# Softmax sums of the layer 3 attention: from VectorE and a spread of reciprocals to a block of ones on TensorE, whole batches on four column groups

## The edit

The row sums on VectorE, the turn and the spread of their inverses and the two ScalarE copies are gone. `weighted(k)` now handles a whole batch (four quads, all four column groups) in every second turn of the loop. Behind the weighted sums it runs the same transposed exponentials once more against a 128x32 block of ones for each head, which gives the sum of each query's row already spread over the 8 features of its head, in the second half of bank 1. VectorE takes the reciprocal of that 128x256 block from PSUM and multiplies. Transposed exponentials have eight buffers instead of six, and VectorE copies every second quad instead of every fourth. The waits that protected bank 0 ahead of `turn_r` move into `project`.

```diff
-            return m % 4 == 1
+            return m % 2 == 1                     # l3a_by_dve: VectorE copies quad m
...
         # ScalarE: exponentials(m)
                 if m >= 4:
                     act.wait_ge(l3a_pT_psum, m - 3)
-                    act.wait_ge(l3a_sum, m - 3)
...
-            def turned_r(half):
-                act.wait_ge(l3a_rT_psum, half + 1)
-                act.activation(c_rT[:, half % 2, :], bank[0][0:32, 0:S], ACT.Copy).then_inc(l3a_rT, 1)
-
-            def spread_r(half):
-                act.wait_ge(l3a_R_psum, half + 1)
-                act.activation(c_R[:, half % 2, :], bank[0][:, 0:256], ACT.Copy).then_inc(l3a_R, 1)
...
         # VectorE
-            def sums(m):
-                at = m % 8 * 4
-                dve.wait_ge(l3a_exp, m + 1)
-                dve.tensor_reduce(c_sum[:, m // 8 % 2, at:at + 4], c_p[:, m % 4, :, :], AX_X, ALU.add).then_inc(l3a_sum, 1)
...
-            def inverse(half):
-                dve.wait_ge(l3a_sum, 8 * half + 8)
-                dve.reciprocal(c_r[:, half % 2, :], c_sum[:, half % 2, :]).then_inc(l3a_r, 1)
             def outputs(half):
+                dve.wait_ge(l3a_av, 2 * half + 2)
+                dve.reciprocal(c_R[:, half % 2, :], bank[1][:, 256:512]).then_inc(l3a_R, 1)
                 dve.wait_ge(l3a_R, half + 1)
-                dve.wait_ge(l3a_av, HP * half + HP)
                 dve.tensor_tensor(c_oT[:, half % 2, :], bank[1][:, 0:256], c_R[:, half % 2, :], ALU.mult).then_inc(l3a_oT, 1)
...
         # TensorE
-            def weighted(n):
+            def weighted(k):
...
-                for g in range(4):
-                    for m in (2 * n, 2 * n + 1):
-                        b, j = divmod(m % NQ, 4)
-                        last = pe.matmul(bank[1][32 * j:32 * j + 32, b % 2 * S:(b % 2 + 1) * S],
-                                         c_v[:, m // NQ % 2, b * 4 + j, 32 * g:32 * g + 32], c_pT[:, m % 6, g, :],
-                                         start=(g == 0), stop=(g == 3))
+                for of_ones in range(2):
+                    at = 2 * S * of_ones + b * S
+                    for g in range(4):
+                        for j in range(4):
+                            w = W("l3_ones", 32 * g, 32) if of_ones else \
+                                c_v[:, k // GB % 2, k % GB * 4 + j, 32 * g:32 * g + 32]
+                            last = pe.matmul(bank[1][32 * j:32 * j + 32, at:at + S], w, c_pT[:, (4 * k + j) % 8, g, :],
+                                             start=(g == 0), stop=(g == 3))
                 last.then_inc(l3a_av, 1)
-            def turn_r(half): ...
-            def spread_r(half): ...
...
                 if 2 <= n < NP + 2:
-                    weighted(n - 2)
+                    if n % 2:
+                        weighted(n // 2 - 1)
```

More of the change, by code:

```diff
@@ L84, in pieces @@
         ("l3_BqT", RANK, 128), ("l3_BkT", RANK, 128), ("l3_BvT", RANK, 128),
-        ("l3_bq", 128, 1), ("l3_bk", 128, 1), ("l3_hm", 128, 4), ("l3_sel", 32, 256), ("l3_bv", 128, 1),
+        ("l3_bq", 128, 1), ("l3_bk", 128, 1), ("l3_hm", 128, 4), ("l3_ones", 128, 128), ("l3_bv", 128, 1),
         ("l3_WoT", 128, 128), ("l3_bo", 1, 128),
@@ L1655, in build @@
         c_p = work(4, 4, S)
-        c_pT = work(6, 4, S)
+        c_pT = work(8, 4, S)
         c_oT, c_R = work(2, 256), work(2, 256)
         c_nmax = work(4, 4)
-        c_sum, c_r = work(2, 32), work(2, 32)
-        c_rT = work(2, S, p=32)
         assert areas[0] <= AHEAD3
@@ L1666, in build @@
         l3a_zeroed, l3a_w_psum, l3a_const, l3a_k_psum, l3a_k, l3a_kpad, l3a_v_psum, l3a_v, l3a_q_psum, l3a_q, l3a_s_psum, \
[L1667 to L1670, removed]
+            l3a_max, l3a_exp, l3a_pT_psum, l3a_pT_act, l3a_pT_dve, l3a_av, \
+            l3a_R, l3a_oT, l3a_y, l3a_half = (
+                sem(f"l3a_{n}") for n in "zeroed w_psum const k_psum k kpad v_psum v q_psum q s_psum max exp pT_psum pT_act pT_dve av R oT y half".split())
         GP = NQ // 2
@@ L1753, in turned_p @@
                 act.wait_ge(l3a_pT_psum, m + 1)
-                if m >= 6:
-                    act.wait_ge(l3a_av, m // 2 - 2)
-                act.activation(c_pT[:, m % 6, :, :], by4(2 + m % 2), ACT.Copy).then_inc(l3a_pT_act, 1)
-            def turned_r(half):
-                act.wait_ge(l3a_rT_psum, half + 1)
-                act.activation(c_rT[:, half % 2, :], bank[0][0:32, 0:S], ACT.Copy).then_inc(l3a_rT, 1)
-            def spread_r(half):
-                act.wait_ge(l3a_R_psum, half + 1)
-                act.activation(c_R[:, half % 2, :], bank[0][:, 0:256], ACT.Copy).then_inc(l3a_R, 1)
+                if m >= 8:
+                    act.wait_ge(l3a_av, m // 4 - 1)
+                act.activation(c_pT[:, m % 8, :, :], by4(2 + m % 2), ACT.Copy).then_inc(l3a_pT_act, 1)
             keys(0)
@@ L1780, in l3a_act @@
                     turned_p(2 * n - 2)
-                if n % HP == 2 and half >= 0:
-                    spread_r(half)
                 if n < NP:
@@ L1786, in l3a_act @@
                     turned_p(2 * n - 1)
-                if n % HP == 1 and half >= 0:
-                    turned_r(half)
                 if at == 4 and i + 1 < NG:
@@ L1802, in maxima @@
                 dve.tensor_reduce(c_nmax[:, m % 4, :], by4(4 + m % 4), AX_X, ALU.max, negate=True).then_inc(l3a_max, 1)
-            def sums(m):
-                at = m % 8 * 4
-                dve.wait_ge(l3a_exp, m + 1)
-                dve.tensor_reduce(c_sum[:, m // 8 % 2, at:at + 4], c_p[:, m % 4, :, :], AX_X, ALU.add).then_inc(l3a_sum, 1)
             def turned_p(m):
                 dve.wait_ge(l3a_pT_psum, m + 1)
-                if m >= 6:
-                    dve.wait_ge(l3a_av, m // 2 - 2)
-                dve.tensor_copy(c_pT[:, m % 6, :, :], by4(2 + m % 2)).then_inc(l3a_pT_dve, 1)
-            def inverse(half):
-                dve.wait_ge(l3a_sum, 8 * half + 8)
-                dve.reciprocal(c_r[:, half % 2, :], c_sum[:, half % 2, :]).then_inc(l3a_r, 1)
+                if m >= 8:
+                    dve.wait_ge(l3a_av, m // 4 - 1)
+                dve.tensor_copy(c_pT[:, m % 8, :, :], by4(2 + m % 2)).then_inc(l3a_pT_dve, 1)
             def outputs(half):
+                dve.wait_ge(l3a_av, 2 * half + 2)
+                dve.reciprocal(c_R[:, half % 2, :], bank[1][:, 256:512]).then_inc(l3a_R, 1)
                 dve.wait_ge(l3a_R, half + 1)
-                dve.wait_ge(l3a_av, HP * half + HP)
                 dve.tensor_tensor(c_oT[:, half % 2, :], bank[1][:, 0:256], c_R[:, half % 2, :], ALU.mult).then_inc(l3a_oT, 1)
@@ L1845, in l3a_dve @@
                 if n < NP:
[L1846 to L1849, removed]
                     if l3a_by_dve(2 * n + 1):
@@ L1905, in turn_p @@
                     last.then_inc(l3a_pT_psum, 1)
-            def weighted(n):
[L1909 to L1913, removed]
-                    pe.wait_ge(l3a_oT, half)
-                for g in range(4):
-                    for m in (2 * n, 2 * n + 1):
-                        b, j = divmod(m % NQ, 4)
-                        last = pe.matmul(bank[1][32 * j:32 * j + 32, b % 2 * S:(b % 2 + 1) * S],
-                                         c_v[:, m // NQ % 2, b * 4 + j, 32 * g:32 * g + 32], c_pT[:, m % 6, g, :],
-                                         start=(g == 0), stop=(g == 3))
-                last.then_inc(l3a_av, 1)
@@ L1923, in turn_r @@
[L1923 to L1932, removed]
+            def weighted(k):
+                half, b = divmod(k, 2)
+                l3a_copied(pe, 4 * k + 3)
+                if k % GB == 0:
+                    pe.wait_ge(l3a_v, k // GB + 1)
+                if b == 0 and half:
+                    pe.wait_ge(l3a_oT, half)
+                for of_ones in range(2):
[6 more added lines that the diff above has]
+                                             start=(g == 0), stop=(g == 3))
+                last.then_inc(l3a_av, 1)
@@ L1934, in project @@
             def project(half):
+                i = half // 2
                 pe.wait_ge(l3a_oT, half + 1)
+                if half % 2:
+                    if i + 2 < NG:
+                        pe.wait_ge(l3a_k, i + 3)
+                    else:
+                        pe.wait_ge(l3a_half, i + 1)
+                elif i + 1 < NG:
+                    pe.wait_ge(l3a_v, i + 2)
+                else:
+                    pe.wait_ge(x_updated, X0 + 4 * L3A + i)
                 pe.matmul(by4(0)[:, 0:2, :], onesb[0:96, :], c_bo[:, :].unsqueeze(1).to_broadcast([96, 2, 128]),
@@ L2215, in packed @@
     put["l3_hm"] = np.tile(np.repeat(np.eye(4), DH8, 0), (4, 1))
-    head = np.repeat(np.eye(H16), DH8, 1)
-    put["l3_sel"] = np.kron(np.eye(2), head)
+    put["l3_ones"] = np.broadcast_to(np.repeat(np.eye(4), DH8, 1).reshape(1, 128), (128, 128))
     put["l3_WvT"] = t("L3_xattn_Wv")
```

## The program it belongs to

```python
x = x + tanh(g_xattn[3]) * L3_xattn(layernorm(x), ctx, ctx, mask, ...)

def L3_xattn(q, k, v, mask, ...):          # B 16, T 128, 16 heads of 8
    Q, K, V = lora_linear(q), lora_linear(k), lora_linear(v)   # split into heads
    scores = einsum('bhqd,bhkd->bhqk', Q, K) / sqrt(8)
    scores = where(mask == 0, -1e9, scores)
    attn = softmax(scores, axis=-1)
    out = einsum('bhqk,bhkd->bhqd', attn, V)
    return einsum('btd,od->bto', merge_heads(out), Wo) + bo
```

## The kernel as it stood

| what | value |
|---|---|
| median of 3 runs | 903.02 us (902.53 to 905.6) |
| the profiled execution: its own time, its span | 904.52 us, 902.7 us |
| busy over the span: PE, DVE, ACT, POOL | 76%, 62%, 42%, 16% |
| transposes of the exponentials, L1904 | x256, first start 716.0 us, last 852.5 us |
| weighted sums, L1918 | x512 (two records each), first start 725.3 us, last 856.3 us |
| softmax sums on DVE, L1807 | x64, 40.7 us busy, 677 ns each |
| copies of transposed exponentials: ACT L1756, DVE L1813 | 0.64 us, 0.68 us each |
| reciprocal of 128x4 on DVE, L1501 (another layer) | 169 ns |

### Its profile

The page is one execution under the profiler, slowest core; times in us unless marked ns, Lnnn a source line. Parts: engine busy times, 40 slices in busy tenths (PEclk is TensorE's granted clock), DMA queues, the critical chain, the costliest instruction groups (busy, mean ns, idle before and its releaser), DMA issues.

```text
span 902.7 us, 11413 instructions
## 1 busy us (share of the span) xinstructions
PE 685.2 (76%) x3677; PEld 458.1 (51%) x3677; DVE 556.6 (62%) x1278; ACT 375.7 (42%) x985; POOL 144.3 (16%) x136
## 2 busy tenths in 40 slices
PE   3645900579946877758889869989898789999988
PEld 2433300547723333327778737665757445556655
DVE  4674698469766555523445677565756468688743
ACT  3212676510123333333222226364645457677611
POOL 1110600077502202231001000001100201000000
PEclk9875955689969769765555569999999989999999
DMA  9300000000000000000000000000000000000000
GB/s 342 130 0 1 1 0 0 0 1 1 1 0 1 0 0 0 0 0 1 0 0 0 1 0 2 0 0 0 0 0 1 1 1 1 1 1 1 2 12 35
DMA packets 2774, 12.18 MB, mean 13 GB/s; under 512 B 432, under 2 KB 560, under 8 KB 2608
## 3 DMA queue, kind: packets, MB, share of 16 engines
q1 hardware_dynamic: 2736, 11.69, 3.3%
HBM read 10.64 MB, written 1.05 MB: 13 GB/s over the span
## 4 chain that ended last, share of the span: by engine, by line
PE 46%; issue 25%; DVE 19%; ACT 4%; POOL 4%; DMA 1%; SPq 0%; DVEq 0%; POOLq 0%; ACTq 0%
PE bank L1581 4%; PE bank L1370 4%; PE bank L1385 3%; PE bank L1562 3%; PE bank L1543 3%; PE bank L1571 2%; PE bank L1593 2%; PE bank L874 2%; PE bank L726 2%; PE bank L714 2%; DVE xn L262 2%; PE bank L1895 2%; PE bank L306 1%; POOL area L971 1%; POOL area L797 1%
## 5 line engine op out<-in xcount | busy, mean ns | idle before, releaser
L292 POOL TENSOR_TENSOR rstd<-var,minus_half 128x4 f32<-128x4 f32 x28 | 30.2, 1078 | 438.9 <-DVE var L245 438.9
L1748 ACT ACTIVATE area<-bank,area 128x128 f32<-128x128 f32 x256 | 74.3, 402 | 5.9 <-DVE area L1802 5.9
L1802 DVE TENSOR_REDUCE area<-bank 128x4 f32<-128x512 f32 x64 | 41.1, 684 | 31.9 <-PE bank L1895 31.9
L306 PE MATMUL bank<-pack,xn 128*128 128x128 f32 x112 | 22.9, 340 | 47.3 <-DVE xn L262 25.2
L726 PE MATMUL bank<-area 128*128 128x128 f32 x96 | 15.2, 336 | 54.7 <-DVE area L692 54.7
L1457 ACT ACTIVATE area<-bank,area 128x128 f32<-128x128 f32 x128 | 45.3, 373 | 12.5 <-DVE area L1508 11.4
L306 PEld LDWEIGHTS bank<-pack,xn 128*128 128x128 f32 x112 | 15.7, 173 | 58.5 <-issue 29.0
L726 PEld LDWEIGHTS bank<-area 128*128 128x128 f32 x96 | 14.8, 249 | 55.7 <-DVE area L692 55.7
L1807 DVE TENSOR_REDUCE area<-area 128x4 f32<-128x512 f32 x64 | 40.7, 677 | 0.3
L797 POOL TENSOR_TENSOR area<-ctx,k_rot 128x512 f32<-128x512 f32 x32 | 40.9, 1314 | 0.0
L1904 PE MATMUL bank<-pack,area 128*128 128x128 f32 x256 | 36.3, 278 | 5.8 <-ACT area L1756 5.1
(11 more groups left out here) (324 smaller groups left out, 1688.3 us busy)
## 6 DMA issues: line engine op xcount, KB each, us to landing
pack<-in_pack SPq DMA_DIRECT2D x1, 4310.0 KB, 23.1
out<-x_all SPq DMA_DIRECT2D x4, 256.0 KB, 2.4
x_all<-in_x SPq DMA_DIRECT2D x1, 768.0 KB, 8.1
area<-in_cell SPq DMA_DIRECT2D x1, 768.0 KB, 9.2
area<-in_seq SPq DMA_DIRECT2D x1, 768.0 KB, 10.7
ctxT<-in_ctxT SPq DMA_DIRECT2D x1, 768.0 KB, 11.8
ctx<-in_ctx SPq DMA_DIRECT2D x1, 768.0 KB, 13.0
pack<-in_pack SPq DMA_DIRECT2D x1, 576.0 KB, 13.4
```

The source lines that it names most:

```text
L306: last = pe.transpose(by4(0)[:, b, :], src[:, b, :], W("ident"))
L1748: last = act.activation(c_p[:, m % 4, g, :], by4(4 + m % 4)[:, g, :], ACT.Exp, bias=c_nmax[:, m % 4, g:g + 1])
L1802: dve.tensor_reduce(c_nmax[:, m % 4, :], by4(4 + m % 4), AX_X, ALU.max, negate=True).then_inc(l3a_max, 1)
```

## Expected

The prediction took TensorE to bound the stage. Gains of 8.5 (turn and spread), 14 (ScalarE's wait) and 2 us (sums), minus 3 and 2.5 for the reciprocal, gave 19 us less: 884 us, range 869 to 911.

## Timing with the edit

Run time went up by 1.0%.

The changed kernel took 914.56 us (median of 20 runs, 905.1 to 916.23) against 904.23 us before (median of 20, 900.65 to 906.8): ratio 1.0101, 95% interval 1.0083 to 1.0118. It is 1.0% slower; 884 us had been forecast.

A forecast was written before the change was run, and what follows sets the result against it.

The forecast's parts named there:

- Four column groups overlap: Weighted sums and sums by ones on TensorE: 64 records for two pairs at 31 ns stay at 2.0 us, nothing added.
- The feared way to a slower kernel: TensorE's matmuls: 62 ns is already the issue pace, 64 records take 4.0 us, 32 us more, 916 us; slower 0.19.
- The reciprocal of 256 elements takes 1.8 us: VectorE behind the last sums: holds the projection up 0.4 us a half, 3 us in all, plus 2.5 us at stage's end.
- TensorE stays at its full clock: Attention stage, 740 to 760 us: TensorE busy 19.30 of 20 us at full granted clock; no term for a fall.
- ScalarE's wait for the spread: Behind the spread, 760.86 to 762.94 us, ScalarE's in-order wait of 2.1 us goes in seven halves, about 14 us.
- Turn and spread: Turn and spread of the inverses removed from TensorE: 0.21 + 0.85 us a half, 8.5 us over eight halves.
- The stage's start gains 2 us: VectorE loses 1.27 us of sums a pair, on the path mainly at the stage's start: about 2 us gained.

## Looking back

### Why the prediction was wrong

The forecast was 884 us, 19 us faster; measured was 914.56 against 904.23 us, 1.0101 times the time before. **The main cause of the slowdown is TensorE's granted clock.** In the profiled executions the attention of layer 3, from its first mask matmul to its last projection, took 144.8 us before and 152.6 after, and of these TensorE ran 6.8 us at 1.2 GHz before and 27.3 after. The low time after lies behind five waits of TensorE: one at the stage's start, as before, and four further on, two of them grown by the change and two new. With matmuls that nobody reads put into those four, the low time fell to 10.2 us, the stage to 144.4 us and the kernel from 914.56 to 906.15 us (1.0044 of the kernel before, interval 1.0027 to 1.0062), though VectorE's results came no sooner and TensorE had more to do. Half of the extra low time is 10.3 us, an estimate of what the clock cost; without it the stage would be 2.4 us shorter than before. Of the 10.3 us, 8.5 lie behind the four waits. The other 1.7 lie at the start and may be chance: behind the same wait of 2.49 us there, with the same program up to it, three traces show 10.2, 10.2 and 3.4 us of low clock. So two things have to be explained: 10 us of clock, and about 17 of the 19 us of gain, which weren't there even at full clock.

- **Four column groups overlap, so the doubled matmuls add nothing: right.** 64 records for two pairs of quads took 1.88 us, 29 ns each, where two alternating groups had taken 2.0 us at 62 ns for half as many. The feared way to a slower kernel, 62 ns as the pace of issue and 32 us more, didn't happen; the kernel was slower by another way that the prediction didn't name. The Trainium skill, "TensorE: Matmul & The Clock Gate", Part 3, says that matmuls in different column groups run concurrently, 2.38 times as fast for three tiles. The trace agrees in kind: from two groups to four, the time for a record fell 2.1 times.
- **The reciprocal of 256 elements takes 1.8 us: right**, 1.75 us in the trace. That it costs TensorE 3 us of waits ahead of the projections and 2.5 at the end was too narrow a view. It held up only the last two projections, by 1.32 and 2.34 us (the last waited 0.60 before), but it also lengthened the four waits behind the projections. With a copy in its place these shrank by 0.34 or 0.25 us each and the kernel took 902.53 us (0.9997 of the kernel before): in the profiled stage 11.7 us less, some 3 us of it waits and some 5 us because the low time behind the four waits fell from 17.1 to 6.8 us; the other 3.4 us are less low clock at the stage's start, ahead of the first reciprocal, and not the copy's doing.
- **TensorE stays at its full clock: the step that failed worst, and it was silent.** The prediction read a granted clock of 1.00 between 740 and 760 us, where TensorE was busy for 19.30 us, and kept it for the kernel after. The kernel before had a fall of its own, 729.4 to 737.4 us at a mean of 0.57 behind a wait of 2.27 us; that was the hint, though two later waits of 1.35 us passed without a fall. Moving the weighted sums into odd turns took them from behind the projection, where they had covered VectorE's update of x and the norm of the next group. Two waits there grew from 1.35 to 2.69 us and two of 1.35 us were new, about 5.4 us of idle time that the sum didn't have (some 4.2 us from moving the sums and 1.2 from the reciprocal, by the run with the copy), and low clock followed each of the four, 17.1 us in all. With the weighted sums of the changed kernel a turn earlier, behind the projection, the clock stood at 1.00 from 740 to 820 us and the kernel took 905.05 us (1.0026); new waits of about 1 us ahead of the projections, for the reciprocal, kept it from gaining more.
- **ScalarE's wait for the spread, 2.1 us in seven halves, 14 us: over-sized.** The chain leaves TensorE at 760.86 us and comes back at 762.94, but TensorE wasn't idle in between. The timeline of TensorE before shows it, a turn without the spread first:

```profile
756.05 1.13 PE L1895 MATMUL bank<-area 32*128 32x512 f32 x4
...
757.11 1.07 PE L1918 MATMUL bank<-area 128*32 128x128 f32 x16
...
759.63 0.70 PE L1895 MATMUL bank<-area 32*128 32x512 f32 x2
...
759.64 0.71 PE L1930 MATMUL bank<-area,pack 32*128 32x128 f32 x4
...
760.16 0.59 PE L1895 MATMUL bank<-area 32*128 32x512 f32 x2
...
760.69 1.07 PE L1918 MATMUL bank<-area 128*32 128x128 f32 x16
...
761.68 0.66 PE L1904 MATMUL bank<-pack,area 128*128 128x128 f32 x4
...
762.94 0.63 PE L1904 MATMUL bank<-pack,area 128*128 128x128 f32 x4 [0.60 <-ACT area L1756]
```

  Weighted sums (L1918) and four transposes (L1904) filled most of it; idle were 0.60 us a half, about 4 us in all instead of 14.
- **Turn and spread take 1.06 us of TensorE a half, 8.5 us: over-sized.** The same lines show the spread (L1930, whose operands lie on partitions 0 to 31) running beside the scores (L1895, in this turn on partitions 64 to 127): scores and spread together take from 759.63 to 760.69 us, 1.06 us, and the scores alone took 756.05 to 757.11, 1.06 us as well. The spread was free; only the turn cost, by its start and that of the next transposes some 0.12 us, or 1 us over eight halves. The chain had charged 0.85 us to a line that only shared the time.
- **The stage's start gains 2 us from the sums that VectorE no longer makes: right in kind, over-sized, and hidden by the clock.** The first norm reached TensorE 15.0 us after the first mask matmul instead of 16.2, 1.2 us sooner. But TensorE waited 2.49 us for it instead of 2.27, since it too had weighted sums taken from ahead of it, and 10.2 us of low clock followed instead of 6.8.

Together, 10 us from ScalarE's wait, 7.5 from the spread, 5.4 of new waits and 1 from the start are 24 us against 17 that were missing. The other way went 0.12 us on each of the 16 batches' sums and some 2 us that the reciprocal's waits stayed under the 5.5 forecast for them and the end; the last 3 us or so were not traced.

What stays open is what exactly brings the clock down. In the kernel before with only the batches changed (901.8 us, 0.9986), one wait of 2.66 us was followed by no low clock, one of 2.75 us by some 3.4 us of it, and of two waits of 1.10 us one by another such stretch and one by none; two waits had grown there as after the full change, low time had doubled to 13.6 us, and the kernel was still no slower; that the four column groups had relieved TensorE, 32 records in 1.0 us instead of 2.0, would account for it. The changed kernel itself spread from 905.1 to 916.23 us, more than the 900.65 to 906.8 of the kernel before, and the clock's mean over the whole kernel agrees: it was 0.822 and 0.821 in the two quickest executions (905.1 and 905.23 us) and 0.807 to 0.817 in the others, all from 910.45 us up. That mean isn't enough by itself, as three of the four executions with the waits filled had 0.813 and took 906.1 to 906.2 us. Where in the kernel the clock fell is known for one execution of each kernel only. The copies that moved from ScalarE to VectorE were not tried by themselves.

### What to carry to other kernels

A chain that leaves an engine doesn't show that the engine was idle, and time that it charges to a line isn't always time that would vanish: look at the timeline of the engine itself, and price a removal by the same turn of the loop without it. When work is regrouped on TensorE, ask what stood behind each wait and covered it; work moved elsewhere may cost nothing itself and still open a wait of 1 to 3 us that costs twice, as idle time and as a stretch at half clock behind it. A few matmuls that nobody reads, put into such a wait, can show whether the clock is the price.

### What the runs showed of the hardware

- Matmuls on 32 rows ran beside matmuls on 32 other rows from another part of the program: the spread's four records hid under four records of scores, 1.06 us with or without them.
- With four column groups in turn, 128x128 matmuls on 32 columns went at 29 ns a record, against 62 with two.
- VectorE's reciprocal took 1.75 us for 256 elements a row from PSUM and 0.35 us for 32 from SBUF, about 6.3 ns for each further element; the multiply of the same block took 0.42 us.
- Stretches at 1.2 GHz of 3.4 us and more followed waits of TensorE of 1.35 us in the changed kernel, while two waits of 1.35 us in the kernel before passed without one; of waits of 1.10 us one had such a stretch behind it and three had none, and one wait of 2.66 us had none. Behind the same wait of 2.49 us, with the same program up to it, three traces show 10.2, 10.2 and 3.4 us at 1.2 GHz. The Trainium skill, "TensorE: Matmul & The Clock Gate", Part 1, says that the number of slow matmuls at a kernel's start varies from run to run of one kernel; these uneven stretches, in the middle of a kernel, agree in kind.
